# Expert tokens: quarter-row gathers and VectorE block transposes in place of whole-row gathers, TensorE transposes and ScalarE copies

## The diff under test

Each indirect DMA now takes 32 tokens as 128 quarter rows of 512 B: partition 32a + t gets quarter a of token t, and four such DMAs fill an expert's buffer. VectorE then transposes this in 32x32 blocks straight into `xgT`; the transposes on TensorE and the copies on ScalarE are gone. The index of a token must therefore stand on four partitions: VectorE masks the lookup's result into four column groups (`by_slot`), and one small matmul with a stacked identity (`fan_out`) spreads it, after which two operations of VectorE make the indices. The routing table has six columns instead of seven. The rows of the layer norm are written to DRAM in their natural order, and the order of the contraction (`p t (j c)`) is set where they are read. What was released by the TensorE transpose (weight slots, gather buffers) is now released by the transpose of `h` and by the block transpose.

```diff
-LOOK = 7
-FAR = 8192
+LOOK = 6
+FAR = 64
...
-        xr = m["xr"].rearrange("p t (c j) -> p t c j", c=DC)
+        xr = m["xr"].rearrange("p t (j c) -> p t c j", c=DC)
+        xr_quarters = xr_d.rearrange("n (a q) -> (n a) q", a=4)
...
# SyncE, weight loads
-                    sp.wait_ge(s_xgTp, e + 3)
+                    sp.wait_ge(s_hTp, e + 1)
...
# GpSimd
             def gather(to, i, s):
-                return pool.indirect_dma_start(xg[:, to, :], None, xr_d, bass.IndirectOffsetOnAxis(ap=idx[:, i:i + 1], axis=0),
-                                               bounds_check=N - 1, oob_is_err=False).then_inc(s, 16)
+                for u in range(4):
+                    pool.indirect_dma_start(xg[:, to, 128 * u:128 * u + 128], None, xr_quarters,
+                                            bass.IndirectOffsetOnAxis(ap=idx[:, i, u:u + 1], axis=0),
+                                            bounds_check=4 * N - 1, oob_is_err=False).then_inc(s, 16)
...
                     pool.wait_ge(s_idx, e + LEAD + 1)
-                    pool.wait_ge(s_xgTp, e + LEAD - XGS + 1)
+                    pool.wait_ge(s_xgT, e + LEAD - XGS + 1)
                     gather((e + LEAD) % XGS, (e + LEAD) % PLACES, s_xg[(e + LEAD) % XGS])
...
# ScalarE
             for t in ACT_ROWS:
-                act.activation(xr[:, t], x_sb[:, t, :].rearrange("p (j c) -> p c j", c=DC), ACT.Identity,
+                act.activation(xr_sb[:, t], x_sb[:, t, :], ACT.Identity,
                                scale=rstd[0:TR, t:t + 1], bias=shift[0:TR, t:t + 1]).then_inc(s_xra, 1)
...
             for e in range(NX + 1):
-                if e + 1 < NX:
-                    act.wait_ge(s_xgTp, e + 2)
-                    xgT_copy((e + 1) % 2).then_inc(s_xgT, 1)
...
# VectorE
-                then(dve, dve.tensor_scalar(t0, look[:, 2:3], -float(FAR), float(FAR), ALU.mult, ALU.add))
-                then(dve, dve.scalar_tensor_tensor(t1, look[:, 0:1], float(TR), t0, ALU.mult, ALU.add))
-                dve.tensor_tensor(idx[:, i:i + 1], look[:, 1:2], t1, ALU.add).then_inc(s_idx, 1)
...
+            def by_slot(b):
+
+                return dve.tensor_tensor(slots[:, b], look[:, None, 0:2].to_broadcast([128, 4, 2]),
+                                         qmask[:, :, None].to_broadcast([128, 4, 2]), ALU.mult)
...
+            def idx_base(b):
+                return dve.tensor_scalar(idx_t[:, :], fanned(b)[:, :, 0], float(4 * TR), quarter[:, :], ALU.mult, ALU.add)
+
+            def idx_of(i, b):
+                return dve.scalar_tensor_tensor(idx[:, i, :], fanned(b)[:, :, 1], 4.0, idx_t[:, :], ALU.mult, ALU.add)
+
+            def read_lookup(e):
+                by_slot(e % 2).then_inc(s_slots, 1)
+                then(dve, place_base())
+                gates_of(e % PLACES)
+                place_of(e % PLACES).then_inc(s_place2, 1)
+
+            def read_fan(e):
+                dve.wait_ge(s_fan, e + 1)
+                then(dve, idx_base(e % 2))
+                idx_of(e % PLACES, e % 2).then_inc(s_idx, 1)
+
+            def xg_transpose(to, b):
+                return dve.transpose(xgT[:, b].rearrange("p c (u t) -> p u c t", u=4),
+                                     xg[:, to, :].rearrange("p (u i c) -> p u c i", u=4, c=DC))
...
+            dve.wait_ge(s_rtab, 4)
+            dve.wait_ge(s_xg[0], 64)
+            xg_transpose(0, 0).then_inc(s_xgT, 1)
             for e in range(NX):
...
-                    index(i % PLACES).then_inc(s_place2, 1)
+                    read_lookup(i)
                     if i + 2 < NX:
                         hot(i % 2, rank[:, i + 2], 0).then_inc(s_hot, 1)
+                if e + 1 < NX:
+                    dve.wait_ge(s_xg[(e + 1) % XGS], 64 * ((e + 1) // XGS + 1))
+                    if e >= 1:
+                        dve.wait_ge(s_hTp, e)
+                    xg_transpose((e + 1) % XGS, (e + 1) % 2).then_inc(s_xgT, 1)
                 dve.wait_ge(s_sg, e + 1)
                 mult(0, bank[GU_BANK[e % 2]]).then_inc(s_h, 1)
+                if i < NX:
+                    read_fan(i)
...
# TensorE
-            def xg_transpose(b):
-                for c in range(DC):
-                    ins = pe.transpose(bank[1][:, c * 128:(c + 1) * 128], xg[:, b, c * 128:(c + 1) * 128], ident[:, :])
-                return ins
+            def fan_out(b):
+
+                return pe.matmul(bank[1][:, 8 * b:8 * b + 8], fan[:, :, :].rearrange("p a t -> p (a t)"),
+                                 slots[:, b].rearrange("p u c -> p (u c)"), start=True, stop=True)
...
-                if e + 1 < NX:
-                    b = (e + 1) % XGS
-                    pe.wait_ge(s_xg[b], 16 * ((e + 1) // XGS + 1))
-                    pe.wait_ge(s_xgT, e + 1)
-                    xg_transpose(b).then_inc(s_xgTp, 1)
                 if e + LEAD < NX:
                     i = e + LEAD
                     pe.wait_ge(s_hot, i + 1)
...
+                    if e + LEAD < NX:
+                        pe.wait_ge(s_slots, e + LEAD + 1)
+                        fan_out((e + LEAD) % 2).then_inc(s_fan, 1)
```

More of the change, by code:

```diff
@@ L150, in layout @@
     m["onehot"] = low[:, 8256:8896].bitcast(BF16).rearrange("p (b t s) -> p b t s", b=2, t=TT)
-    m["rtab"] = low[0:TR, 8896:10016].bitcast(BF16).rearrange("p (e t c) -> p e t c", e=NX, t=TT)
+    m["rtab"] = low[0:TR, 8896:8896 + NX * TT * LOOK // 2].bitcast(BF16).rearrange("p (e t c) -> p e t c", e=NX, t=TT)
     m["route"] = low[:, 5696:7232]
@@ L372, in gps_layer @@
         sixes = sb("sixes", [128, TT])
-        idx_t = sb("idx_t", [128, PLACES, 2])
-        idx = sb("idx", [128, PLACES], I32)
+        place_t = sb("place_t", [128, 1])
+        idx_t = sb("idx_t", [128, 4])
+        idx = sb("idx", [128, PLACES, 4], I32)
+        quarter = sb("quarter", [128, 1])
+        mod32 = sb("mod32", [128, 32])
+        fan = sb("fan", [128, 4, 32], BF16)
+        slots = sb("slots", [128, 2, 4, 2], BF16)
         place = sb("place", [128, PLACES], I32)
@@ L409, in gps_layer @@
         s_look = sem("s_look")
-        s_idx01 = sem("s_idx01")
+        s_slots = sem("s_slots")
+        s_fan = sem("s_fan")
         s_idx = sem("s_idx")
@@ L417, in gps_layer @@
         s_basef = sem("s_basef")
-        s_xgTp = sem("s_xgTp")
         s_xgT = sem("s_xgT")
@@ L755, in _ @@
             for t in range(TT):
-                pool.memset(rtab[:, :, t, 0], float(t))
-                pool.memset(sixes[:, t:t + 1], float(-TOPK * t - 1))
-            pool.memset(rtab[:, :, :, 2], 1.0)
+                pool.memset(rtab[:, :, t, 0], float(t - FAR))
+                pool.memset(sixes[:, t:t + 1], float(t - FAR - TT * (TOPK * t + 1)))
             pool.tensor_copy(rtab[:, :, :, 1], prow[0:TR, :, None].to_broadcast([TR, NX, TT])).then_inc(s_place, 1)
@@ L1001, in _ @@
                     act.wait_ge(s_gates, u)
-                    act.copy(rtab[:, :, :, 2 + u].rearrange("p e t -> p t e"), parts[u - 2][0:TR]).then_inc(s_rtab, 1)
+                    act.copy(rtab[:, :, :, 1 + u].rearrange("p e t -> p t e"), parts[u - 2][0:TR]).then_inc(s_rtab, 1)
                 shared_silu(u)
@@ L1006, in _ @@
             GU_BANK, OV = (3, 4), 6
-            def xgT_copy(b):
-                return act.copy(xgT[:, b], bank[1][:, :].rearrange("p (c n) -> p c n", c=DC))
             def hT_copy(o, out_bank):
@@ L1023, in _ @@
             act.wait_ge(s_xrd, 32)
-            act.wait_ge(s_xgTp, 1)
-            xgT_copy(0).then_inc(s_xgT, 1)
             for e in range(NX + 1):
-                if e + 1 < NX:
-                    act.wait_ge(s_xgTp, e + 2)
-                    xgT_copy((e + 1) % 2).then_inc(s_xgT, 1)
                 if e >= 1:
@@ L1062, in _ @@
                     with act.If(u < n_extra):
-                        hold(act, "act", s_xgTp, u + NX + 1)
-                        xgT_copy(0).then_inc(s_xgT, 1)
                         hold(act, "act", s_U, u + NX + 1)
@@ L1111, in _ @@
             then(dve, dve.tensor_scalar(quad[:, :], quad[:, :], prow[:, :], None, ALU.is_le))
+            then(dve, dve.tensor_reduce(quarter[:, :], quad[:, 1:4], AX, ALU.add))
+            dve.tensor_scalar(quarter[:, :], quarter[:, :], float(4 * TR * FAR), None, ALU.add)
+            then(dve, dve.tensor_reduce(mod32[:, :], ident[:, :].rearrange("p (u t) -> p t u", u=4), AX, ALU.add))
+            dve.tensor_copy(fan[:, :, :], mod32[:, None, :].to_broadcast([128, 4, 32]))
             dve.wait_ge(s_chosen, 2)
@@ L1388, in sum_and_normalize @@
                 for t in DVE_ROWS:
-                    dve.tensor_scalar(xr[:, t], x_sb[:, t, :].rearrange("p (j c) -> p c j", c=DC), mv[0:TR, t, 0:1], rstd[0:TR, t:t + 1],
+                    dve.tensor_scalar(xr_sb[:, t], x_sb[:, t, :], mv[0:TR, t, 0:1], rstd[0:TR, t:t + 1],
                                       ALU.subtract, ALU.mult).then_inc(s_xr, 1)
@@ L1460, in _ @@
             dve.wait_ge(s_place, 1)
```

(42 more changed lines are left out.)

## The program it belongs to

```python
def _swiglu_ffn(x, wg, wu, wd):
    return jax.nn.silu(x @ wg) * (x @ wu) @ wd

xn = _layernorm(x)
x = x + gnn(xn, edge_attr, ...) + mix(xn, ...)

h = _layernorm(x)                       # (625, 512)
probs = softmax(h @ Wr)                 # 64 experts
top_w, top_i = top_k(probs, 6)
gate = scatter(top_w / sum(top_w))      # (625, 64)
routed = sum over e of _swiglu_ffn(h, Wg[e], Wu[e], Wd[e]) * gate[:, e:e + 1]
shared = sum over 2 of _swiglu_ffn(h, sWg, sWu, sWd)
out = x + shared + routed               # all in float32
```

## Baseline

| | before |
|---|---|
| median of 3 runs | 982.18 us (981.55 to 985.39) |
| span of the profiled execution | 983.0 us |
| TensorE matmul busy in the span | 855.9 us (87%) |
| VectorE busy | 541.1 us (55%) |
| ScalarE busy | 260.3 us (26%) |
| GpSimd busy | 284.4 us (29%) |
| HBM read and written | 290.26 MB and 26.62 MB |

### One profiled run, no edit

One profiled execution on the slowest core, in us unless ns is written; L12 is line 12 of the kernel. 1 busy time (PEld: TensorE's weight loads), 2 busy tenths in 40 slices (PEclk: granted clock), 3 DMA queues, 4 the chain that ended last, 5 costly groups with the idle time before them and its releaser, 6 DMA issues. The chain is left out here.

```text
span 983.0 us, 21549 instructions
## 1 busy us (share of the span) xinstructions
PE 855.9 (87%) x7785; PEld 549.8 (56%) x7785; DVE 541.1 (55%) x1631; ACT 260.3 (26%) x578; POOL 284.4 (29%) x271
## 2 busy tenths in 40 slices
PE   2488887976676699999999899999999999999991
PEld 1244454633342686666566576667666666656660
DVE  7998999999789683332333333333333333333216
ACT  2112111212311432332322232332233222223230
POOL 5666443433101012222222222223222322222111
PEclk9689999989788699999999999999999999999996
DMA  8755687656489806999889999999987999999976
GB/s 284 267 181 174 221 266 231 211 188 202 138 217 392 343 17 241 339 350 377 337 289 363 379 389 413 397 364 402 381 333 289 401 413 388 380 379 361 409 271 260
DMA packets 76936, 300.76 MB, mean 306 GB/s; under 512 B 13730, under 2 KB 14119, under 8 KB 58548
## 3 DMA queue, kind: packets, MB, share of 16 engines
q1 hardware_dynamic: 57256, 254.21, 68.2%
q0 software_dynamic: 17280, 38.48, 12.0%
q10 hardware_dynamic: 2252, 6.06, 1.7%
HBM read 290.26 MB, written 26.62 MB: 322 GB/s over the span
## 5 line engine op out<-in xcount | busy, mean ns | idle before, releaser
L1905 PE MATMUL bank<-arena,low 128*64 128x256 f32 x2048 | 242.0, 385 | 0.9 <-issue 0.9
L1260 DVE TENSOR_TENSOR arena<-arena 128x288 f32 (+1 forms) x640 | 235.3, 445 | 13.5 <-POOL spare L723 4.4
L1905 PEld LDWEIGHTS bank<-arena,low 128*64 128x64 f32 x2048 | 140.1, 137 | 76.1 <-issue 13.5
L1742 PE MATMUL bank<-arena,multi 128*32 128x256 f32 x1584 | 119.9, 436 | 59.5 <-DVE arena L1260 59.4
L1930 PE MATMUL bank<-arena,low 128*64 128x256 f32 x1392 | 161.6, 379 | 1.1 <-ACT low L1012 1.1
L764 POOL DMA_INDIRECT low<-xr_d,idx x64 | 90.7, 1418 | 234.4 <-DVE place L1492 179.4
L768 POOL DMA_INDIRECT y_d<-low,place x64 | 67.4, 1053 | 258.3 <-ACT low L1019 179.3
L1930 PEld LDWEIGHTS bank<-arena,low 128*64 128x64 f32 x1392 | 100.2, 137 | 51.5 <-ACT low L1012 1.3
L1742 PEld LDWEIGHTS bank<-arena,multi 128*32 128x32 f32 x1584 | 59.8, 123 | 113.8 <-issue 46.9
L701 POOL DMA_INDIRECT arena<-xn_d,ssel x79 | 106.1, 1344 | 36.2 <-issue 21.8
L1019 ACT ACTIVATE low<-bank,gcol 64x256 f32<-64x256 f32 x174 | 81.8, 470 | 105.7 <-PE bank L1930 104.6
(11 more groups left out here) (224 smaller groups left out, 718.9 us busy)
## 6 DMA issues: line engine op xcount, KB each, us to landing
arena<-in_L_ffn_Wg_dram SPq DMA_DIRECT2D x64, 1024.0 KB, 10.2
arena<-in_L_ffn_Wu_dram SPq DMA_DIRECT2D x64, 1024.0 KB, 12.7
arena<-in_L_ffn_Wd_dram SPq DMA_DIRECT2D x64, 1024.0 KB, 10.3
arena<-in_edge_attr_dram SPq DMA_DIRECT2D x88, 256.0 KB, 4.9
arena<-y_d SPq DMA_DIRECT2D x5, 1250.0 KB, 7.0
sums_d<-arena ACTq DMA_DIRECT2D x18, 256.0 KB
arena<-sums_d SPq DMA_DIRECT2D x4, 896.0 KB
arena<-in_L_mix_W_qkv_dram SPq DMA_DIRECT2D x2, 1024.0 KB, 18.6
```

Of the source, the lines that this page charges most:

```text
L1260: return dve.tensor_tensor(prod[:, buf, 0:n, EXT * p:EXT * p + EXT], x1[b][:, 0:n, bass.ds(i1, EXT)], x2[b][:, 0:n, bass.ds(i2, EXT)], ALU ...
L1742: ins = pe.matmul(bank[2 * b + c // 2][at:at + 32, 256 * (c % 2):256 * (c % 2) + 256], pair[:, pairs, i, 32 * s:32 * s + 32], prod[:, buf, ...
L1905: ins = pe.matmul(out_bank[64 * h:64 * h + 64, w * HF:(w + 1) * HF], xgT[:, b, k, 64 * o:64 * o + 64], gu[:, slot, w, k, h * HF:(h + 1) * HF],
```

## Measured

Faster: a run takes 0.51% less time than it did.

| | before | after |
|---|---|---|
| median | 982.12 us (20 runs) | 977.02 us (20 runs) |
| span of the profiled execution | 983.0 us | 971.8 us |
| ratio, with 95% interval | | 0.9949 (0.9931 to 0.9967) |

The kernel became about 5 us faster, half a per cent. The forecast was 964 us, with 946 us as the low end and 984 us as the high end.

The account below looks back on a forecast made before the run. The prediction took TensorE to bound the expert loop, with the DMA engines close behind deciding how much gain is kept. Sum: 982 - 22 (loop) + 4 (start) = 964 us, range 946 to 984.

Parts of the forecast that it names:

- 40.5 us of transposes: Expert loop, TensorE: 256 transposes go, priced at 40.5 us by their row in the profile.
- 5 us of fan-out: Expert loop, TensorE: the added matmul, one instruction where four stood, costs at most a quarter of the transposes, by estimate 5 us.
- 35 us net: Expert loop, TensorE: transposes out and fan-out in leave about 585 - 35 = 550 us.
- TensorE as the limit of the loop: Expert loop, 375 to 960 us: TensorE is the limit, busy for 580.46 of 585 us.
- The DMA engines taking back 13 of the 35 us, by late weights: Expert loop: DMA needs 522 to 565 us, weights are sometimes late, so the loop takes 563 us, not 550.
- 15 us more of DMA time: Expert loop, gathers: four times the packets at a quarter of the size add 0 to 57 us, taken as 15.
- The net of 22 us in the loop: Expert loop: expected at 563 us, 22 less than before, after DMA limits TensorE's gain.
- GpSimd and VectorE having room: Expert loop: GpSimd's 6.7 us per expert fits 9.1 us of loop; VectorE's block transpose, about a microsecond, fits in slack.
- Four microseconds at the start: Start of the expert loop: the first gathers are three issues longer, costing some 4 us.

## Review

### Why the prediction was wrong on the size

**The main cause: the matmuls taken off TensorE were worth 0.48 us an expert, not 0.63 us, and the one put in cost 0.26 us, not 0.08 us.** The prediction had TensorE lose 40.5 us of transposes and take on 5 us of fan-out, 35 us net, of which it kept 22. With the transposes alone left out, rounds of the kernel before shrank by a median of 0.48 us, about 30 us in 63 rounds. With the fan-out alone left out, rounds of the kernel after shrank by another 0.26 us, 16 us in 61 rounds. What the change itself took off TensorE is about 0.20 us a round; in the profiled executions the rounds became 13.2 us shorter over the whole loop. This is the step that failed, twice on the same term: the 40.5 us were the summed busy time of instructions that overlap with their neighbours (0.60 us busy, 0.44 us to the start of the next group), and a single matmul of eight columns was priced at an eighth of four transposes, though it also stands between two products that ran into each other before (1.78 us from the start of one to the start of the other without it, 1.99 us with it).

The Trainium skill (Perfetto Trace Analysis, Identifying the Most-Contended Engine) says that the busy time of matmuls is not a good measure of how close TensorE is to its roofline, because pipelined instructions look smaller in the trace. Here the busy time misled as a price, and to the other side: 40.5 us of busy transposes held up the stream for about 30 us.

**TensorE as the limit of the loop: right.** Of 63 rounds 49 shortened by about 0.20 us, long and short ones alike, and most by 0.43 to 0.49 us when the transposes went and nothing came in. The granted clock in the loop was 1.00 before and after.

**The DMA engines taking back 13 of the 35 us, by late weights: wrong here.** There were never 35 us to take from. The prediction counted four times the packets for the gathers and 15 us more of DMA time. The software queue went from 17280 to 20352 packets over the whole execution, 16 more for each of the 192 added gathers, with its bytes unchanged at 38.5 MB; its time grew by about 7 us in 560. Over 400 to 950 us of the kernel after, the trace shows no wait of TensorE for weights. The limit itself lies close behind: with the transposes left out and nothing put in, the last down products waited 7.9 us for their weights, and 26.3 us of shorter rounds became 20 us of time. The net of 22 us in the loop came from a wrong gain and a wrong loss.

**GpSimd and VectorE having room: right on the average, not in the shortest rounds.** The block transpose took 1.115 us and stood in slack. The four gathers start 1.30 us apart and the scatter behind them starts a next gather 1.34 us later, 6.55 us for an expert. The mean round has 9.1 us, but after the first the shortest ones have 6.08 us. Near these, VectorE waited for gathers, 6.1 us in four waits over 400 to 950 us, and ScalarE for scatters, 8.0 us in three. Most of it stayed in slack: six of the 63 rounds grew, by 2.6 us in all; the trace puts one of them (0.83 us) down to a late scatter, and in others TensorE stood idle with no wait that the profile shows. With half of the gathers left out of the loop, VectorE's waits for them there were gone, and the kernel gained 1 us, less than the intervals can tell. In the two kernels in which TensorE still transposed the rows, but the gathers were split, a late gather held TensorE up for 2.0 to 2.1 us in one round.

**Four microseconds at the start: right in size by luck, for the wrong reason.** The first gate product came 24.47 us behind the choice of experts instead of 20.47. The prediction put this down to three further gather issues. With two of the first three experts' four gathers left out, the time stayed at 977.41 us and the first gate product at 24.45 us. What holds it is VectorE's order of work. In the kernel after:

```profile
364.67 0.16 DVE L1506 SCALAR_TENSOR_TENSOR idx<-bank,idx_t 128x4 int32<-128x4 f32 x1
364.74 0.36 DVE L1408 TENSOR_TENSOR low<-low,bank 128x208 f32<-128x208 f32 x1
365.02 0.20 DVE L1541 COPY multi<-bank 1x64 f32<-1x64 f32 x1
...
366.92 0.14 DVE L1551 CAST vrow<-multi 1x1 int32<-1x1 f32 x1
367.00 1.08 DVE L1520 STREAM_TRANSPOSE low<-low 128x512 f32<-128x512 f32 x1
```

Before, TensorE made the first transposes ahead of and beside this chain of small operations; now they stand behind it on the same engine. By the Trainium skill (TensorE: Matmul & The Clock Gate, Architectural detail: the array is 16× 32×32, not 1× 128×128), VectorE's queue is a strict first-in, first-out one; the trace agrees, as the transpose starts right behind the operation that writes the last flag (366.92 and 367.00 us). That moving the transpose ahead of the flags would bring time back was not tried, and when the four gathers had landed the trace does not show. By the trace the flags take 2.0 us (365.02 to 367.00), about half of the loss; another 1.3 us is there before them, as the third expert's lookup starts 17.53 us behind the choice of experts instead of 16.27.

**What stays open.** The stages of the two profiled executions add up to 11.2 us less (-1.1 to the choice of experts, +4.0 at the start, -13.2 in the rounds, -0.9 at the end), while the medians differ by 5.1 us, 0.3 to 0.7%. The other 6.1 us are the place of these two executions among those of their kernels. A timed execution takes 1.7 to 1.9 us more than its span, so the span of 983.0 us before stands for about 984.8 us, by estimate 2.7 us above the median of 982.12. The one after took 973.62 us, 3.4 us below the median of 977.02. By estimate the regular part (0.20 us a round, 12 us, less 4.0 us at the start) would give 8 us; what takes 3 us of that in the median execution, no run here shows. The kernel with the gathers alone split behaves alike: 14 us by the medians, 7 us by the profiled spans (990.1 against 983.0 us), and its profiled execution, 991.89 us, was 4.0 us below its median of 995.91 us.

### What to carry to other kernels

Price work on a pipelined TensorE by the distance between the starts of the groups around it, not by the busy time of its row, and price a small matmul by what it does to the overlap of its neighbours. When work moves from a full engine to a free one, look at what stands ahead of it in the free engine's order, above all in the first round, where nothing has been prefetched. Compare a new per-round cost with the shortest rounds, not with the mean. Before adding up the stages of two profiled executions, see where each lies among the timed ones.

### What was not expected of the hardware

An indirect DMA of 128 quarter rows held GpSimd for 1.03 us on the mean, about as long as one of whole rows at its fastest (1.02 us); the whole-row gathers before had a median of 1.61 us. Starts of successive quarter gathers are 1.30 us apart. Four times the gathers thus cost GpSimd 2.9 times the time (262.6 against 90.7 us).
